# VectorE's order at the start of three MLPs: the first element's low parts between the second element's row statistics

## The chip, the cores and the metric

The kernel runs on one core of one Trainium2 chip. The core has five engines that run side by side and meet through semaphores: TensorE (matmuls, PE in the profile, with PEld for its weight loads), VectorE (DVE), ScalarE (ACT), GpSimd (POOL) and SyncE (SP, which issues the DMAs). The metric is the device time of one execution in microseconds (us). Lower is better.

## What is computed

The reference is a chain of four cross-attention layers over 4 batch elements of 512 tokens with 512 features each. Layers 0, 2 and 3 end in an MLP, and these three MLPs are what the change touches:

```python
h = norm(x) * scale + offset          # layer norm in L0 and L3, rms norm without offset in L2
h = gelu(h @ w1 + b1) @ w2 + b2       # 512 -> 2048 -> 512
x = x + h
```

Products are kept near float32 precision by splitting each operand into a rounded "high" part and the "low" rest, and adding three matmuls (high*high, high*low, low*high).

## The kernel before

The program is a row of stages, one after the other with a barrier of all engines between them: the two attentions of layer 0, its MLP (tag `l0m`), layers 1 and 2 with the second MLP (`l2m`), the attention of layer 3 and its MLP (`l3m`). One function, `mlp_stage`, makes all three MLPs. Each engine has its order of work written out by hand, and semaphores tie the orders together. The 2048 tokens are four elements c = 0 to 3 of four row tiles (128 tokens by 512) each. The hidden width is done in four blocks f of 512.

For each element the normalised rows are made, turned and split before the first matmuls can use them:

- VectorE, `moments(c)`: four `bn_stats` (L2459, one for each row tile), four `bn_aggr` (L2461), and then an add of eps to the variance (L2467; in the rms norm of `l2m` L2463 to L2465). ScalarE, `roots(c)`: the square root (L2403). VectorE, `scale_rows(c)`: a reciprocal (L2471) and four `tensor_scalar` that write the scaled rows (L2478, in `l2m` L2476); the last of them tells `rows_ready`.
- TensorE, `turn(c)`: waits for `rows_ready` and turns 16 blocks of 128x128 into PSUM (L2343).
- ScalarE, `turned_out(c)`: for each of four blocks k it writes the high part of the norm (L2412) and then the full value back to PSUM (L2413), and signals `scaled_ready`.
- VectorE, `lows(c)`: waits for each `scaled_ready` and subtracts high from full (L2486). TensorE's first matmuls of an element wait for these low parts.

Meanwhile GpSimd splits the first weight blocks: four casts and four subtractions for w1 (L2321, L2323), then the same for w2 (L2326, L2328). In `l2m` the rows come from DRAM: element c=1 is waited for by `rows_loaded[1]`, and w2 is loaded only when all four `scale_rows` are done.

VectorE's order at the start is `moments(0)`, `scale_rows(0)`, `moments(1)`, `lows(0)`, `scale_rows(1)`, `moments(2)`, `moments(3)`, `lows(1)`, `scale_rows(2)`, `scale_rows(3)`, and then the splits of the hidden blocks (`split_hidden`, L2507 and L2509) with `lows(2)` and `lows(3)` among them. TensorE's order is `turn(0)`, half of the first up product `ups(0,0)`, `turn(1)`, the other half, half of `ups(0,1)`, `turn(2)`, a quarter, `turn(3)`, the last quarter, `downs(0,0)`. From there on up and down products follow each other to the end of the stage. `link` counts VectorE's instructions on a semaphore and waits on it where a later instruction reads what an earlier one wrote.

Of the kernel before, what the change touches and what calls it, by code (L numbers as in the profile page):

```python
# [36 lines left out]
TPB = S // P  # L37
# [2202 lines left out]
def mlp_stage(n, tag, scale, offset, row, first, second, bias, activation, kind="layer", eps=1e-5, src_dram=None, kept=None, out_dram=None):  # L2240

    nc = n.nc
    with ExitStack() as mem:
# [9 lines left out]
        stats = n.sbuf(f"{tag}_stats", [P, B, TPB, 6], F32, mem)  # L2253
# [4 lines left out]
        rows_loaded = [n.sem(f"{tag}_rows_loaded{c}") for c in range(B)] if src_dram is not None else None  # L2258
# [12 lines left out]
        def element(c):  # L2271

            return (c + B - 1) % B if src_dram is not None else c

        def splits(f):

            return KT + f

        def turned_bank(c, k):

            return up[:, k, :] if c == 0 else down[:, k, :]
# [160 lines left out]
        @block.vector  # L2442
        def _(dve):
            links = [0]

            def link(instruction, wait=True):
                links[0] += 1
                instruction.then_inc(chain, 1)
                if wait:
                    dve.wait_ge(chain, links[0])  # L2450

            def source(c, j):
                return (rows[0], rows[1], rows[0], raw2)[c][:, j, :] if src_dram is not None else n.x[:, c * TPB + j, :]

            def moments(c):
                if src_dram is not None and c:
                    dve.wait_ge(rows_loaded[c], 16)
                for j in range(TPB):
                    link(dve.bn_stats(stats[:, c, j, :], source(c, j)), j == TPB - 1)  # L2459
                for j in range(TPB):  # L2460
                    link(dve.bn_aggr(mean_var[:, c, j, :], stats[:, c, j, :]), j == TPB - 1)  # L2461
                if kind == "rms":
                    link(dve.tensor_tensor(second_moment[:, c, :], mean_var[:, c, :, 0], mean_var[:, c, :, 0], ALU.mult))  # L2463
                    link(dve.tensor_tensor(second_moment[:, c, :], second_moment[:, c, :], mean_var[:, c, :, 1], ALU.add))
                    dve.tensor_scalar(second_moment[:, c, :], second_moment[:, c, :], eps, None, ALU.add).then_inc(variance_ready, 1)  # L2465
                else:
                    dve.tensor_scalar(second_moment[:, c, :], mean_var[:, c, :, 1], eps, None, ALU.add).then_inc(variance_ready, 1)  # L2467

            def scale_rows(c):
                dve.wait_ge(deviation_ready, c + 1)  # L2470
                link(dve.reciprocal(inverse[:, c, :], deviation[:, c, :]))  # L2471
                if c >= 2:
                    dve.wait_ge(tile_turned, KT * (c - 1))
                for j in range(TPB):
                    if kind == "rms":
                        last = dve.tensor_scalar(rows[c % 2][:, j, :], source(c, j), inverse[:, c, j:j + 1], None, ALU.mult)  # L2476
                    else:
                        last = dve.tensor_scalar(rows[c % 2][:, j, :], source(c, j), mean_var[:, c, j, 0:1],  # L2478
                                                 inverse[:, c, j:j + 1], ALU.subtract, ALU.mult)
                last.then_inc(rows_ready, 1)  # L2480

            def lows(c):
                for k in range(KT):
                    here = slice(c * S, (c + 1) * S)
                    dve.wait_ge(scaled_ready, c * KT + k + 1)
                    dve.tensor_tensor(norm_lo[:, k, here], turned_bank(c, k), norm_hi[:, k, here].bitcast(F32), ALU.subtract)\  # L2486
                        .then_inc(low_ready, 1)

            def split_w1(f):
                dve.wait_ge(raw1_loaded, 16 * (f + 1))  # L2490
                dve.tensor_copy(w1h[:, :, :], raw1[:, :, :]).then_inc(w1_high, 1)
                dve.wait_ge(w1_high, splits(f))
                dve.tensor_tensor(w1l[:, :, :], raw1[:, :, :], w1h[:, :, :].bitcast(F32), ALU.subtract).then_inc(w1_ready, 1)

            def split_w2(f):
                dve.wait_ge(raw2_loaded, 16 * (f + 1))
                dve.tensor_copy(w2h[:, :, :], raw2[:, :, :]).then_inc(w2_high, 1)
                dve.wait_ge(w2_high, splits(f))
                dve.tensor_tensor(w2l[:, :, :], raw2[:, :, :], w2h[:, :, :].bitcast(F32), ALU.subtract).then_inc(w2_ready, 1)

            def split_hidden(f, c, blocks=range(KT)):
                for m in blocks:
                    i = f * UPS + c * KT + m
                    dve.wait_ge(hidden_ready, i + 1)
                    if m == 0 and (f or c >= 2):
                        dve.wait_ge(down_done, f * DOWNS + (c - 1) * TPB)
                    dve.tensor_copy(hh[:, c % 2, m, :], hidden[:, i % 2, :]).then_inc(hidden_high, 1)  # L2507
                    dve.wait_ge(hidden_high, i + 1)
                    dve.tensor_tensor(hl[:, c % 2, m, :], hidden[:, i % 2, :], hh[:, c % 2, m, :].bitcast(F32),  # L2509
                                      ALU.subtract).then_inc(hidden_split, 1)  # L2510

            def add_downs(f, c):
                for j in range(TPB):
                    i, t = c * TPB + j, element(c) * TPB + j
                    if f == 0:
                        dve.wait_ge(bias_added, i + 1)
                    dve.wait_ge(down_done, f * DOWNS + i + 1)
                    dve.tensor_tensor(n.x[:, t, :], down[:, j, :], n.x[:, t, :], ALU.add).then_inc(down_added, 1)

            moments(0)  # L2520
            scale_rows(0)
            moments(1)
            lows(0)
            scale_rows(1)
            moments(2)
            moments(3)
            lows(1)
            scale_rows(2)
            scale_rows(3)
            split_hidden(0, 0)  # L2530
            split_hidden(0, 1, (0, 1))
            lows(2)
            split_hidden(0, 1, (2,))
            lows(3)
            split_hidden(0, 1, (3,))
            add_downs(0, 0)
            for f in range(FB):
                if f:
                    split_w2(f)
                    split_hidden(f, 0)  # L2540
                for c in range(0 if f else 1, B):
                    if c + 1 < B:
                        split_hidden(f, c + 1)
                    if f + 1 < FB and c == B - 2:
                        split_w1(f + 1)
                    add_downs(f, c)
# [96 lines left out]
```

## Time and profile before

| | us |
|---|---|
| three timed runs: median (lowest to highest) | 2775.24 (2771.02 to 2775.98) |
| the profiled execution, its own time | 2773.97 |
| its span in the trace | 2772.2 |
| TensorE busy in the span | 2636.9 (95%) |
| VectorE busy | 1441.9 (52%) |
| ScalarE busy | 790.8 (29%) |
| GpSimd busy | 389.1 (14%) |

Times in the rows are us from the start of the span. An engine's busy share is a mean over stages with different limits, so a change in one stage has to be read in that stage's rows. `l0m` begins at 743.9, `l2m` at 1814.6 and `l3m` at 2397.2.

### The profile page before, as it was taken

To read this page: it belongs to the slowest core of one execution; us is meant where nothing else is said; L and a number is where in the kernel's file an instruction comes from. 1 tells how busy PE (TensorE), PEld (TensorE's weight loads), DVE (VectorE), ACT (ScalarE), POOL (GpSimd) and SP (SyncE) were. 2 spreads that over 40 slices of the span, in tenths; PEclk is the share of its full clock that TensorE was granted. 3 is DMA by queue.
4 is the path that set the end of the run, shared out by engine and by line. 5 is a ranking of instruction groups with operands and counts; after the bars stand their busy time and mean duration, and the time that the engine had idled before them with its cause. 6 is when DMAs were issued, how large, how long until landed. Compare 5 with 4: busy or idle time off the path is not lost. (4 is left out here: it accounts for less than half of the span.)

```text
span 2772.2 us, 30411 instructions
## 1 busy us (share of the span) xinstructions
PE 2636.9 (95%) x12328; PEld 1926.2 (69%) x12328; DVE 1441.9 (52%) x2269; ACT 790.8 (29%) x1375; POOL 389.1 (14%) x282
## 2 busy tenths in 40 slices
PE   9999999999899999989999999979999889799999
PEld 7787778777678888745454454358888666578887
DVE  5456566645764443345445454375344586763443
ACT  4313332233231111215335353431111254321110
POOL 0000000000130000014334243431000310220000
PEclk9999999999999999999999999989999999999999
DMA  4101110110100000222212222120000100100001
GB/s 192 46 35 43 61 55 22 46 61 1 50 16 31 31 0 1 94 88 55 55 40 58 55 49 49 40 110 31 16 16 1 69 1 0 65 16 16 31 1 61
DMA packets 35605, 118.29 MB, mean 43 GB/s; under 512 B 8069, under 2 KB 8198, under 8 KB 25994
## 3 DMA queue, kind: packets, MB, share of 16 engines
q1 hardware_dynamic: 35466, 116.35, 12.7%
q8 instruction: 98, 1.61, 0.2%
q14 instruction: 41, 0.34, 0.0%
HBM read 81.18 MB, written 7.34 MB: 32 GB/s over the span
## 5 line engine op out<-in xcount | busy, mean ns | idle before, releaser
L1607 DVE TENSOR_REDUCE l_top<-l_slot 128x1 f32<-128x512 f32 x256 | 170.7, 679 | 203.4 <-PE l_slot L1409 202.8
L1558 ACT ACTIVATE l_weighed<-l_across 128x512 f32<-128x512 f32 (+1 forms) x320 | 183.6, 594 | 290.1 <-PE l_across L1433 286.7
L389 PE MATMUL l_wide<-l_key_map,l_norm 128*128 128x260 f32 x1024 | 235.3, 383 | 2.7 <-ACT l_norm L544 2.3
L389 PEld LDWEIGHTS l_wide<-l_key_map,l_norm 128*128 128x128 f32 x1024 | 191.8, 190 | 32.1 <-ACT l_norm L544 2.7
L1433 PE MATMUL l_across<-l_q_stack,l_k_stack 99*128 99x512 f32 (+1 forms) x320 | 192.2, 604 | 10.9 <-ACT l_weighed L1558 7.7
L1236 POOL TENSOR_TENSOR l_paired<-l_weighed 128x2048 f32<-128x2048 f32 x32 | 145.5, 4547 | 378.5 <-ACT l_weighed L1558 322.8
L725 DVE TENSOR_TENSOR x<-l_added,x 128x512 f32<-128x512 f32 x128 | 87.0, 687 | 80.7 <-PE l_added L131 60.6
L1433 PEld LDWEIGHTS l_across<-l_q_stack,l_k_stack 99*128 99x128 f32 (+1 forms) x320 | 57.6, 181 | 96.9 <-issue 65.6
L2421 ACT ACTIVATE l0m_hidden<-l0m_up,columns 128x512 f32<-128x512 f32 x64 | 44.2, 692 | 271.3 <-PE l0m_up L131 258.9
L2421 ACT ACTIVATE l3m_hidden<-l3m_up,columns 128x512 f32<-128x512 f32 x64 | 44.2, 692 | 270.9 <-PE l3m_up L131 258.6
L1409 PE MATMUL l_slot<-l_k_stack,l_q_stack 97*128 97x512 f32 x256 | 111.2, 434 | 10.4 <-DMA l_k_stack<-l_k_parts 5.8
L2421 ACT ACTIVATE l2m_hidden<-l2m_up,columns 128x512 f32<-128x512 f32 x64 | 44.2, 693 | 269.4 <-PE l2m_up L131 259.1
L129 PE MATMUL l_added<-l_value_map_hi,l_probs_T_hi 128*128 128x512 f32 x256 | 112.1, 438 | 6.9 <-DVE x L725 2.4
L129 PE MATMUL l2m_up<-l2m_norm_hi,l2m_w1h 128*128 128x512 f32 x256 | 101.1, 395 | 2.9 <-DVE l2m_norm_lo L2486 2.7
L129 PE MATMUL l3m_up<-l3m_norm_hi,l3m_w1h 128*128 128x512 f32 x256 | 100.6, 393 | 2.9 <-POOL l3m_w1l L2323 1.4
L129 PE MATMUL l0m_up<-l0m_norm_hi,l0m_w1h 128*128 128x512 f32 x256 | 100.7, 394 | 1.9 <-ACT l0m_hidden L2421 0.9
L130 PE MATMUL l_added<-l_value_map_lo,l_probs_T_hi 128*128 128x512 f32 x256 | 101.8, 398 | 0.0
L131 PE MATMUL l_added<-l_value_map_hi,l_probs_T_lo 128*128 128x512 f32 x256 | 101.4, 396 | 0.0
L130 PE MATMUL l2m_up<-l2m_norm_lo,l2m_w1h 128*128 128x512 f32 x256 | 100.6, 393 | 0.0
L131 PE MATMUL l2m_up<-l2m_norm_hi,l2m_w1l 128*128 128x512 f32 x256 | 100.5, 393 | 0.0
L131 PE MATMUL l0m_up<-l0m_norm_hi,l0m_w1l 128*128 128x512 f32 x256 | 99.9, 390 | 0.0
L129 PE MATMUL l2m_down<-l2m_w2h,l2m_hh 128*128 128x512 f32 x256 | 99.7, 389 | 0.2 <-DVE l2m_norm_lo L2486 0.2
(394 smaller groups left out, 5944.3 us busy)
## 6 DMA issues: line engine op xcount, KB each, us to landing
l_k_stack<-l_k_parts SPq DMA_DIRECT2D x192, 72.0 KB, 2.0
l_q_stack<-l_q_parts SPq DMA_DIRECT2D x192, 64.0 KB, 2.0
l_wk<-in_weights SPq DMA_DIRECT2D x9, 1024.0 KB, 4.8
l_wv<-in_weights SPq DMA_DIRECT2D x9, 1024.0 KB, 4.7
l_wo<-in_weights SPq DMA_DIRECT2D x9, 1024.0 KB, 4.8
l_wqT<-in_weights SPq DMA_DIRECT2D x8, 1024.0 KB, 6.9
l0m_raw<-in_weights SPq DMA_DIRECT2D x8, 1024.0 KB, 4.8
l2m_raw<-in_weights SPq DMA_DIRECT2D x8, 1024.0 KB, 4.8
```

The source lines that it names most:

```text
L129: pe.matmul(out, lh, rh, start=start, stop=False)
L130: pe.matmul(out, lh, rl, start=False, stop=False)
L131: return pe.matmul(out, ll, rh, start=False, stop=stop)
L389: last = pe.matmul(wide[:, j, 0:W], norm[:, k, at:at + P], key_map[:, k, b, :, :].rearrange("p h c -> p (h c)"), start=k == 0, stop=k == K ...
L725: dve.tensor_tensor(n.x[:, t, :], added[:, t % 2, :], n.x[:, t, :], ALU.add).then_inc(s["out_added"], 1)
L1236: pool.tensor_tensor(paired[:, :, :], weighed[:, first % RING, :, :], weighed[:, (first + 1) % RING, :, :], ALU.add)\
L1409: pe.matmul(slot[:, i % 2, :], q_stack[0:ROW + 1, g % 2, j, t * P:(t + 1) * P], k_stack[0:ROW + 1, g % 2, j, 0:S], start=True, stop=True). ...
L1433: pe.matmul(across[0:height(c), use % 2, :], k_stack[0:LAST, g % 2, j, keys_of(c)], q_stack[0:LAST, g % 2, j, :], start=True, stop=True).t ...
L1558: act.activation(weighed[0:height(c), (CHUNKS * g + c) % RING, j, :], across[0:height(c), use % 2, :], ACT.Exp)\
L1607: dve.tensor_reduce(top[:, t, j:j + 1], slot[:, i % 2, :], AX.X, ALU.max, negate=True).then_inc(s["top_ready"], 1)
L2421: act.activation(hidden[:, i % 2, :], up[:, m, :], activation, bias=n.col(bias, f * KT + m))\
```

## The change

It reorders VectorE's instructions in `mlp_stage`, and so in all three MLPs. The four `bn_stats` of `moments` become a function of their own, `bn(c, tiles)`, with the wait for the loaded rows. For element 1 two of them stay ahead of `lows(0)` and the other two go behind it, and with them the four `bn_aggr` and the eps add of `moments(1)`, which stood ahead of `lows(0)` before. No instruction is added or removed, and no other engine's order changes.

```diff
+            def bn(c, tiles=range(TPB)):
+                if src_dram is not None and c and 0 in tiles:
+                    dve.wait_ge(rows_loaded[c], 16)
+                for j in tiles:
+                    link(dve.bn_stats(stats[:, c, j, :], source(c, j)), j == TPB - 1)
+
             def moments(c):
-                if src_dram is not None and c:
-                    dve.wait_ge(rows_loaded[c], 16)
-                for j in range(TPB):
-                    link(dve.bn_stats(stats[:, c, j, :], source(c, j)), j == TPB - 1)
                 for j in range(TPB):
                     link(dve.bn_aggr(mean_var[:, c, j, :], stats[:, c, j, :]), j == TPB - 1)
...
+            bn(0)
             moments(0)
             scale_rows(0)
+            bn(1, (0, 1))
+            lows(0)
+            bn(1, (2, 3))
             moments(1)
-            lows(0)
             scale_rows(1)
+            bn(2)
             moments(2)
+            bn(3)
             moments(3)
             lows(1)
             scale_rows(2)
```

## Rows read from the trace of the kernel before

**Rows 1.** Busy times summed over 800:1095, 1865:2170, 2450:2768: length, then each engine.

```profile
sum 918.00, PE 918.00 PEld 760.10 DVE 385.68 ACT 115.70 POOL 42.34; mean PE 306.00 PEld 253.37 DVE 128.56 ACT 38.57 POOL 14.11
```

**Rows 2.** Chain of waits that ended last, in l3m: start, length, instruction.

```profile
2409.38 0.69 DVE l3m_norm_lo L2486
2410.19 3.85 DVE l3m_rows L2478 x4
...
2436.98 0.70 DVE l3m_norm_lo L2486
2437.72 1.11 PE l3m_down L2343 x4
```

**Rows 3.** Timeline of VectorE in l3m: start, length, instruction, [idle before <- releaser].

```profile
2397.21 2.47 DVE L2459 BATCH_NORM_STATS2 l3m_stats<-x 128x6 f32<-128x512 f32 x4 [0.93 <-PEq L110]
...
2400.13 0.17 DVE L2467 TENSOR_SCALAR l3m_second<-l3m_mean_var 128x4 f32<-128x4 f32 x1
...
2400.79 1.91 DVE L2478 TENSOR_SCALAR l3m_rows<-x,l3m_mean_var,l3m_inverse 128x512 f32<-128x512 f32 x4
...
2409.38 0.69 DVE L2486 TENSOR_TENSOR l3m_norm_lo<-l3m_up,l3m_norm_hi 128x512 fp32r<-128x512 f32 x1 [0.64 <-ACT l3m_up L2413]
2409.99 0.17 DVE L2471 RECIPROCAL l3m_inverse<-l3m_deviation 128x4 f32<-128x4 f32 x1
2410.19 3.85 DVE L2478 TENSOR_SCALAR l3m_rows<-x,l3m_mean_var,l3m_inverse 128x512 f32<-128x512 f32 x4
...
2416.87 0.27 DVE L2467 TENSOR_SCALAR l3m_second<-l3m_mean_var 128x4 f32<-128x4 f32 x1
...
2422.64 1.91 DVE L2478 TENSOR_SCALAR l3m_rows<-x,l3m_mean_var,l3m_inverse 128x512 f32<-128x512 f32 x4
```

**Rows 4.** Timeline of GpSimd in l3m.

```profile
2409.57 1.27 POOL L2323 TENSOR_TENSOR l3m_w1l<-l3m_raw,l3m_w1h 128x512 fp32r<-128x512 f32 x1
...
2415.82 1.29 POOL L2328 TENSOR_TENSOR l3m_w2l<-l3m_raw,l3m_w2h 128x512 fp32r<-128x512 f32 x1
...
2417.74 1.29 POOL L2328 TENSOR_TENSOR l3m_w2l<-l3m_raw,l3m_w2h 128x512 fp32r<-128x512 f32 x1
```

**Rows 5.** Timeline of TensorE in l3m.

```profile
2410.89 0.50 PE L129 MATMUL l3m_up<-l3m_norm_hi,l3m_w1h 128*128 128x512 f32 x1 [0.94 <-POOL l3m_w1l L2323]
...
2414.43 1.91 PE L2343 MATMUL l3m_down<-ident,l3m_rows 128*128 128x128 f32 x16
```

**Rows 6.** Timelines of GpSimd, VectorE and TensorE in l0m.

```profile
756.48 0.61 POOL L2326 CAST l0m_w2h<-l0m_raw 128x512 fp32r<-128x512 f32 x1
...
757.16 4.51 DVE L2478 TENSOR_SCALAR l0m_rows<-x,l0m_mean_var,l0m_inverse 128x512 f32<-128x512 f32 x4
...
761.73 1.97 PE L2343 MATMUL l0m_down<-ident,l0m_rows 128*128 128x128 f32 x16 [0.88 <-DVE l0m_rows L2478]
```

**Rows 7.** Timelines of VectorE, ScalarE and TensorE in l2m.

```profile
1821.90 2.47 DVE L2459 BATCH_NORM_STATS2 l2m_stats<-l2m_rows 128x6 f32<-128x512 f32 x4 [1.34 <-DMA l2m_rows<-l_rows_dram]
...
1825.78 0.70 ACT L2413 ACTIVATE l2m_up<-l2m_up,columns 128x512 f32<-128x512 f32 x1
...
1828.76 1.68 DVE L2476 TENSOR_SCALAR l2m_rows<-l2m_rows,l2m_inverse 128x512 f32<-128x512 f32 x4
...
1826.99 0.76 PE L129 MATMUL l2m_up<-l2m_norm_hi,l2m_w1h 128*128 128x512 f32 x1 [2.70 <-DVE l2m_norm_lo L2486]
...
1834.97 1.91 PE L2343 MATMUL l2m_down<-ident,l2m_rows 128*128 128x128 f32 x16
```

**Rows 8.** Windows: from:to, length, busy (instructions) of five engines, granted clock, DMA share, GB/s.

```profile
757.00:780.60 23.60, 21.38 (x107) 17.25 (x107) 23.15 (x51) 12.32 (x20) 7.41 (x8) 1.00 0.27 90
...
1827.00:1831.80 4.80, 4.80 (x11) 3.76 (x12) 4.76 (x11) 0.00 (x0) 0.38 (x1) 0.50 0.29 123
...
1837.20:1841.20 4.00, 4.00 (x19) 3.31 (x18) 2.80 (x7) 3.98 (x9) 0.00 (x0) 1.00 0.00 0
1841.20:1857.40 16.20, 15.55 (x83) 12.30 (x82) 15.83 (x28) 12.38 (x21) 7.67 (x8) 1.00 0.34 130
```

## The prediction, made before the changed kernel ran

> **What bounds the kernel now.** I read the busy times first: TensorE is busy in 95% of the span, so the question in each MLP is where TensorE still waits. Then came the busy times by stretch, which answer it: once the up and down products follow each other, TensorE is busy 918.00 of 918.00 us over the three MLPs [rows 1]. There a delay or a gain from the start of a stage is handed on in full to its end, and the barrier hands it on to the next stage. So only the start of each MLP counts, some 40 us (in l3m 2397.2 to 2437.7 [rows 2, 3]).
>
> The chain of waits says who sets that start. In l3m the chain is not on TensorE: it goes through the last subtraction of lows(0), then straight into scale_rows(1), on through VectorE's further work, and reaches TensorE again at turn(3), 2437.72 [rows 2]. The reader is to see that the gap between lows(0) and scale_rows(1) is on the path that sets the end, and that is where the change puts work. The timelines, read last, give the sizes. In l0m VectorE's stretch from lows(0) to the hidden splits is 23.15 of 23.60 us busy [rows 8], so there too VectorE's queue sets the pace.
>
> **What the change moves, l0m and l3m.** Nothing is added or removed. Two bn_stats, four bn_aggr and the eps add go from ahead of lows(0) to behind it.
>
> What it can gain: lows(0) may begin sooner. But its last subtraction starts only when ScalarE delivers the fourth block: it stands idle 0.64 us for that today [rows 3]. So the end of lows(0) does not move; only the first subtraction can. TensorE's first up products have no use for it either: the fourth block waits for GpSimd's w1 low part, 0.94 us at 2410.89 [rows 5]. Gain taken: nothing. The moved work was hidden by the waits on ScalarE; that cover is what is given up.
>
> What it costs: after lows(0) ends, VectorE must finish two bn_stats, the aggregates, the eps add, wait for ScalarE's root, and take the reciprocal before the first scaling. The same steps for element 0, with four bn_stats, take 2400.79 - 2397.21 = 3.58 us [rows 3]. Four bn_stats are about 2.5 of this, so two are 1.25, and the tail costs 3.58 - 1.25 = 2.33. Today the reciprocal starts at 2409.99 and the scaling at 2410.19, so 0.20 of it is there already. Net 2.13 us later, while GpSimd is out of the way.
>
> It is not. The four scalings take 1.91 us when GpSimd rests (2400.79, 2422.64) and 3.85 and 4.51 when it splits weights [rows 3, 6]. The eps add shows the same: 0.17 alone, 0.27 at 2416.87, where it ends at 2417.14, just behind the GpSimd subtraction that ends at 2417.11 [rows 3, 4]. So such a VectorE instruction waits for the GpSimd instruction under way, and the eps add, which stood beside waits until now, comes onto the path. Its place: (2400.13 - 2397.21) - 1.25 = 1.67 behind the start of the tail.
> - l3m: 2409.99 + 1.67 = 2411.66. GpSimd's subtraction ends at 2410.84 [rows 4]; undisturbed, a cast of 0.61 [rows 6] and a subtraction of 1.27 follow, some 2411.47 to 2412.75. The eps add falls into it and ends near 2412.78. The root and reciprocal take 2400.79 - 2400.13 - 0.17 = 0.49, so the scalings start at 2413.3, with a cast nearly over. Four scalings with two casts and two subtractions between them take 4.51 from the start of a subtraction (l0m); less about half a us for what is over of the first, 4.0. End 2417.3 against 2414.04: +3.3.
> - l0m: the tail starts at 756.96, the eps add at 758.6. GpSimd's cast of 756.48 and a subtraction end near 758.4, so it meets a cast and ends near 759.0; scalings from 759.5, 0.4 into a subtraction: 4.51 - 0.4 = 4.1. End 763.6 against 761.67: +2.0.
>
> The bounds of each: 1.9 (eps add free, scalings somewhat shorter) to 3.4 (2.13 and a whole GpSimd subtraction). I take the worked values.
>
> Here the Trainium skill, "SBUF — State Buffer", section "Who interferes with whom", says that VectorE and GpSimd share a port pair as an exclusive lock, held for a whole instruction, which `tensor_scalar` in a two-port mode needs. The 0.27 us row agrees. Without that rule the sum would be 2.13 twice; with it, that and up to one GpSimd instruction each.
>
> What is late next: rows_ready(1), so turn(1), now at 761.73 and 2414.43 [rows 5, 6]; and VectorE's moments(2), moments(3), lows(1) and the scalings behind them, which queue behind scale_rows(1). In both stages VectorE's queue is full, so the later start of the queue goes on to turn(3) unshortened. SyncE and GpSimd are passed by nothing: no DMA of these stages hangs on rows_ready there.
>
> **l2m.** Here lows(0) is late today: the rows of element 1 come by DMA, bn_stats starts at 1821.90 after 1.34 idle, and TensorE waits 2.70 us for the first low part, then runs at half clock (0.50, the 1.2 GHz level) [rows 7, 8]. After the change the two bn_stats end at 1823.15 and the subtractions follow ScalarE's pace, the last from 1826.5 (ScalarE's fourth block: 1825.78 + 0.70) to 1827.2. The tail is 2.33 and 0.4 for the two squares of the rms norm; GpSimd's w1 split is nearly over. Scalings from 1829.9 instead of 1828.76: VectorE +1.1. TensorE starts its up products 2.7 earlier, and turn(1) at about 1831.6 instead of 1834.97, 3.4 earlier; by that ScalarE delivers element 1 early, and the idle time of VectorE in lows(1), 4.00 - 2.80 = 1.2 [rows 8], goes. VectorE is then at 1.1 - 1.2 = -0.1, and from 1841.2 its queue is full again (15.83 of 16.20 [rows 8]), as is the w2 load, which waits for the last scaling. Sum -0.1; bounds +1.1 (the idle time stays) and -3.4 (TensorE's front counts in full).
>
> **The sum.** 2.0 + 3.3 - 0.1 = +5.2 us. Against the profiled execution: 2773.97 + 5.2 = 2779.2. The runs' median is 1.27 above that execution, so 2775.24 + 5.2 = 2780.4.
>
> **The rivals.**
> - *TensorE's clock.* In l0m TensorE's gap before turn(1) grows from 0.88 to about 2.8 us, in l3m from none to about 2.9. In l2m a gap of 2.70 was followed by 4.80 us at half clock [rows 7, 8]. If the same follows here and counts, each costs half of 4.8: +4.8, together +10.0, 2785.2. Against it: while TensorE is slow, VectorE's queue is late too and covers it; TensorE would have to end the second half of ups(0,0) later than ScalarE can free its banks. It decides from about 2.5 us of lost work on. "TensorE: Matmul & The Clock Gate" in the Trainium skill, "Part 1: The HAM clock gate", says that idleness halves the clock and activity gives it back; the 0.50 row agrees.
> - *TensorE's front decides in l2m.* Then its 3.4 us are kept: 2.0 + 3.3 - 3.4 = +1.9, 2777.1. For it: the 2.70 gap is the longest wait of the three starts. Against it: VectorE's full queue from 1841.2.
> - *Not slower: the later scalings escape GpSimd.* If the split is over when scale_rows(1) starts, the scalings take 1.91: l0m 2.13 - 2.60, l3m 2.13 - 1.94, so -0.5 + 0.2 - 0.1 = -0.4, 2774.8. It decides from the point where GpSimd ends before about 2412.4. Against it: GpSimd works until 2419.03 [rows 4].
> - *No effect.* The tail is absorbed somewhere that I don't see: 2775.2.
>
> **How the numbers follow.** Forecast 0.72, clock 0.10, front 0.08, escape 0.05, no effect 0.05. The likeliest case's own range is 2 x 1.9 - 0.1 = +3.7 to 2 x 3.4 + 0.2 = +7.0: 2778.9 to 2782.2. A measurement of this kernel tells about 0.2% from no change, 5.55 us, and the forecast of +5.2 (0.19%) lies just inside: of its 0.72 I put 0.42 within and 0.30 above. Slower: 0.30 + 0.10 = 0.40. Faster: 0.03, only if escape and front come together. Within: 0.57. For the range I add the scatter of the runs, 5 us from lowest to highest, and half of the way to the clock case above: 2775.0 to 2784.0.
>
> **What would show it.** Right: in the timelines of l0m and l3m the subtractions keep their end, then two bn_stats follow, and the scalings start 2.1 to 3.3 us later; turn(1) has a gap of 2 to 3 us; turn(3) is later by as much. In l2m TensorE's 2.70 gap is gone and turn(3) about where it was. Wrong: turn(3) in l0m or l3m not later, an eps add at 0.17 where I see it held, or half clock in turn(1) that moves turn(3) by more than the rows' start.

## The result and the profile after

The changed kernel ran at a median of 2779.97 us (2774.74 to 2786.70, 20 runs). The kernel before, run beside it, had 2772.74 us (20 runs, the same kernel that showed 2775.24 in its first three); one execution of it took 10457 us; it is left out of the ratio, not out of this median. The ratio of the two is 1.0023, 95% interval 1.0015 to 1.0031: slower, by 6.4 us on 2772.74 (4.2 to 8.6). The prediction was 2780.4 us, an effect of +5.2, with most of the chance on "within 0.2%". The measured effect, 0.23%, is just above that bound, and the interval (0.15% to 0.31%) reaches below it.

VectorE in the three starts of the changed kernel (start, length, instruction, idle before it); its eps add is now L2469, the scalings L2480 (L2478 in l2m), the low parts L2488:

```profile
757.03 0.69 DVE L2488 TENSOR_TENSOR l0m_norm_lo<-l0m_up,l0m_norm_hi 128x512 fp32r<-128x512 f32 x1 [0.65 <-ACT l0m_up L2413]
757.63 1.28 DVE L2459 BATCH_NORM_STATS2 l0m_stats<-x 128x6 f32<-128x512 f32 x2
...
759.36 0.37 DVE L2469 TENSOR_SCALAR l0m_second<-l0m_mean_var 128x4 f32<-128x4 f32 x1
...
760.22 4.04 DVE L2480 TENSOR_SCALAR l0m_rows<-x,l0m_mean_var,l0m_inverse 128x512 f32<-128x512 f32 x4
...
1820.29 3.03 DVE L2478 TENSOR_SCALAR l_rows<-l_rows,l2m_inverse 128x512 f32<-128x512 f32 x4
...
1832.66 1.68 DVE L2478 TENSOR_SCALAR l2m_rows<-l2m_rows,l2m_inverse 128x512 f32<-128x512 f32 x4
...
1841.02 2.48 DVE L2488 TENSOR_TENSOR l2m_norm_lo<-l2m_down,l2m_norm_hi 128x512 fp32r<-128x512 f32 x4
...
2412.06 0.69 DVE L2488 TENSOR_TENSOR l3m_norm_lo<-l3m_up,l3m_norm_hi 128x512 fp32r<-128x512 f32 x1 [0.65 <-ACT l3m_up L2413]
2412.67 1.28 DVE L2459 BATCH_NORM_STATS2 l3m_stats<-x 128x6 f32<-128x512 f32 x2
...
2414.40 1.18 DVE L2469 TENSOR_SCALAR l3m_second<-l3m_mean_var 128x4 f32<-128x4 f32 x1
...
2416.06 4.12 DVE L2480 TENSOR_SCALAR l3m_rows<-x,l3m_mean_var,l3m_inverse 128x512 f32<-128x512 f32 x4
...
2426.08 2.48 DVE L2488 TENSOR_TENSOR l3m_norm_lo<-l3m_down,l3m_norm_hi 128x512 fp32r<-128x512 f32 x4
```

Beside it, the last low part of lows(0) in l0m of the kernel before, whose scalings of [rows 6] follow at 757.16:

```profile
756.35 0.69 DVE L2486 TENSOR_TENSOR l0m_norm_lo<-l0m_up,l0m_norm_hi 128x512 fp32r<-128x512 f32 x1 [0.65 <-ACT l0m_up L2413]
```

GpSimd in l2m and l3m of the changed kernel:

```profile
1821.72 1.32 POOL L2323 TENSOR_TENSOR l2m_w1l<-l2m_raw,l2m_w1h 128x512 fp32r<-128x512 f32 x1
...
2414.26 1.29 POOL L2328 TENSOR_TENSOR l3m_w2l<-l3m_raw,l3m_w2h 128x512 fp32r<-128x512 f32 x1
```

TensorE's turn(1) in l0m and l3m of the changed kernel:

```profile
764.32 2.45 PE L2343 MATMUL l0m_down<-ident,l0m_rows 128*128 128x128 f32 x16 [2.79 <-DVE l0m_rows L2480]
...
2420.23 2.87 PE L2343 MATMUL l3m_down<-ident,l3m_rows 128*128 128x128 f32 x16 [2.87 <-DVE l3m_rows L2480]
```

The clock that TensorE was granted over these two (from:to, length, busy time of five engines, clock):

```profile
764.32:766.77 2.45, 2.45 (x17) 2.45 (x18) 2.42 (x5) 1.75 (x3) 1.08 (x1) 0.77 0.24 33
2420.23:2423.10 2.87, 2.87 (x17) 2.87 (x18) 2.80 (x10) 2.17 (x4) 1.70 (x2) 0.66 0.16 23
```

The reader is to see, beside [rows 3, 5, 6], the tail standing where [rows 2] had scale_rows(1): two bn_stats begin as the last low part ends, and the scalings come 2.50 us (l0m) and 3.31 us (l3m) behind its end, where they came 0.12 us behind it before. In l3m the eps add is held for 1.18 us and ends at 2415.58, just behind GpSimd's subtraction that ends at 2415.55. TensorE's gap before turn(1) is 2.79 us in l0m (0.88 before) and 2.87 in l3m (none before), and part of turn(1) then runs at the lower of the two clock levels: 0.77 and 0.66 granted, where 1.00 is 2.4 GHz and 0.50 is 1.2 GHz.

The start of downs(0,0), TensorE's first down product, in l0m and l3m, of the kernel before:

```profile
789.68 0.39 PE L129 MATMUL l0m_down<-l0m_w2h,l0m_hh 128*128 128x512 f32 x1
...
2441.89 0.39 PE L129 MATMUL l3m_down<-l3m_w2h,l3m_hh 128*128 128x512 f32 x1
```

and of the changed kernel:

```profile
791.09 0.39 PE L129 MATMUL l0m_down<-l0m_w2h,l0m_hh 128*128 128x512 f32 x1
...
2447.04 0.39 PE L129 MATMUL l3m_down<-l3m_w2h,l3m_hh 128*128 128x512 f32 x1
```

Because the stages begin at slightly different times in each execution, the traces are compared by stage: us from the stage's first bn_stats to the end of scale_rows(1), to the end of the last low part of element 3, and to the start of downs(0,0). All are worked out from the timelines of VectorE and TensorE, to 0.01 (757.03 and so on above, less 744.57, 1816.32 and 2399.89, where the stages of this trace begin; 743.89, 1814.57 and 2397.21 in the first trace of before).

| kernel | l0m | l2m | l3m |
|---|---|---|---|
| before | 17.78 / 47.31 / 45.79 | 15.86 / 45.61 / 44.07 | 16.83 / 46.38 / 44.68 |
| changed | 19.69 / 49.17 / 46.52 | 18.01 / 46.33 / 44.77 | 20.29 / 49.77 / 47.15 |
| new order in l2m alone | 17.79 / 47.35 / 46.30 | 18.00 / 46.32 / 44.75 | 17.01 / 46.59 / 43.94 |
| new order in l0m, l3m alone | 19.68 / 49.15 / 46.53 | 15.67 / 43.99 / 42.44 | 20.20 / 49.68 / 47.03 |
| all four bn_stats behind | 21.12 / 50.59 / 47.95 | 19.20 / 47.52 / 46.71 | 20.73 / 50.21 / 47.58 |
| old order, split held | 15.19 / 45.01 / 42.36 | 15.70 / 44.01 / 42.46 | 15.44 / 46.85 / 45.82 |
| new order, split held | 17.36 / 47.21 / 44.57 | 17.00 / 45.31 / 44.42 | 17.07 / 48.47 / 47.42 |
| new order, TensorE filled | 19.70 / 49.17 / 47.57 | 18.05 / 46.37 / 44.80 | 19.71 / 49.20 / 47.53 |
| old order, split gated | 15.19 / 44.69 / 43.63 | 15.68 / 43.99 / 42.44 | 15.51 / 45.37 / 42.73 |
| before, l2m filled | 17.79 / 47.34 / 44.71 | 15.90 / 44.21 / 42.66 | 17.00 / 46.57 / 45.01 |
| before, second trace | 17.81 / 47.38 / 44.75 | 15.88 / 45.55 / 44.01 | 17.02 / 46.59 / 46.37 |
| before, third trace | 17.79 / 47.36 / 44.72 | 15.87 / 45.66 / 44.12 | 16.87 / 46.45 / 46.26 |
| gated, l2m filled | 15.19 / 44.72 / 42.08 | 15.70 / 44.01 / 42.48 | 15.46 / 45.29 / 42.68 |

The third figure is the one that sets the end: from the start of downs(0,0) to the stage's last instruction it is 327.28 to 327.30 us in l0m and l3m of all thirteen traces (327.29 to 327.44 in l2m). The last low part is not: from it to the stage's end it is 324.6 to 327.1 us. So a low part that is later by some time need not make the stage longer by as much.

### The profile page after: what moved, and what is told of

It is laid out like the page before. It is cut to its first block and busy times, and to the rows that moved or that the text cites. A ratio compares the mean times of both kernels' runs of the same rounds, so it can differ in the third digit from the quotient of the medians.

```text
span 2777.3 us, 30411 instructions
## 1 busy us (share of the span) xinstructions
PE 2638.5 (95%) x12328; PEld 1926.9 (69%) x12328; DVE 1442.3 (52%) x2269; ACT 791.9 (29%) x1375; POOL 395.3 (14%) x282
## 5 line engine op out<-in xcount | busy, mean ns | idle before, releaser
L2421 ACT ACTIVATE l2m_hidden<-l2m_up,columns 128x512 f32<-128x512 f32 x64 | 44.2, 693 | 271.0 <-PE l2m_up L131 265.6
L2421 ACT ACTIVATE l3m_hidden<-l3m_up,columns 128x512 f32<-128x512 f32 x64 | 44.2, 692 | 270.1 <-PE l3m_up L131 264.8
L2421 ACT ACTIVATE l0m_hidden<-l0m_up,columns 128x512 f32<-128x512 f32 x64 | 44.2, 692 | 270.1 <-PE l0m_up L131 264.4
L130 PE MATMUL l0m_up<-l0m_norm_lo,l0m_w1h 128*128 128x512 f32 x256 | 100.3, 392 | 0.0
L130 PE MATMUL l3m_up<-l3m_norm_lo,l3m_w1h 128*128 128x512 f32 x256 | 100.1, 391 | 0.0
L131 PE MATMUL l3m_up<-l3m_norm_hi,l3m_w1l 128*128 128x512 f32 x256 | 100.1, 391 | 0.0
```

Source lines behind the costliest of these rows:

```text
L130: pe.matmul(out, lh, rl, start=False, stop=False)
L131: return pe.matmul(out, ll, rh, start=False, stop=stop)
L2421: act.activation(hidden[:, i % 2, :], up[:, m, :], activation, bias=n.col(bias, f * KT + m))\
```

## The experiments

**The change in parts.** The new order in l2m alone (the lines that this replaces are not shown):

```diff
+            if src_dram is not None:
                 bn(1, (0, 1))
                 lows(0)
                 bn(1, (2, 3))
                 moments(1)
                 scale_rows(1)
+            else:
+                bn(1)
+                moments(1)
+                lows(0)
+                scale_rows(1)
```

> The new order in l2m alone, the old one in l0m and l3m. The tail theory (the added time is the two bn_stats, aggregates, eps add and root between lows(0) and scale_rows(1), on the path in l0m and l3m) expects these two stages as before: 17.8 and 16.8 us from the first bn_stats to the end of scale_rows(1), +-0.3. In l2m it expects scale_rows(1) 1.1 us later, or up to 2.2 if a GpSimd instruction catches one of scale_rows(0), and the last lows(3) within -0.4 to +0.8 us of before; in all 0 us, ratio 1.000 (0.999 to 1.001). The rival that TensorE's earlier front in l2m counts expects -3.4 us, ratio 0.9988.

Measured 1.0018 (1.0005 to 1.0030): slower, where 0 was expected, and the rival's gain did not come. scale_rows(1) and the last low part of l0m and l3m are as before in its trace; l2m is 0.7 later at the last low part and at downs(0,0). The same condition turned round gives the other part:

> The new order in l0m and l3m, the old one in l2m. The tail theory expects the whole cost here: scale_rows(1) ends 1.9 to 3.5 us later behind the first bn_stats in each of the two, together +4 to +7 us, ratio 1.0015 to 1.0025, as the changed kernel. The rival that the slowdown comes from l2m (there scale_rows(1) ended 2.15 us later in the changed kernel's trace) expects no more than half of that, +3 us or less, ratio below 1.0011.

Measured 1.0020 (1.0007 to 1.0033), as expected, with 1.9 and 3.4 us at scale_rows(1). The two parts together are 1.0038, more than the whole's 1.0023, but each interval is 3.5 us wide on either side, so the times don't say how the whole is shared out between the stages. What stood out was in l2m, where the old order ran and ended at 43.99 instead of 45.61.

**One step further.**

```diff
-            bn(1, (0, 1))
             lows(0)
-            bn(1, (2, 3))
+            bn(1)
             moments(1)
```

> A further step of the same change: all four bn_stats of element 1 behind lows(0), in all three MLPs, none ahead of it. The tail theory expects the tail longer by two bn_stats, 1.25 us, in each: against the changed kernel +1.2 each in l0m and l3m and up to +1.2 in l2m, so against before +7.5 to +10.5 us, ratio 1.0027 to 1.0038. A rival, that the cost is GpSimd's interference with the eps add and the scalings and not the length of the tail, expects no further step beyond a random +-1.3 us in each stage: +4 to +7.5, ratio 1.0015 to 1.0027.

Measured 1.0035 (1.0021 to 1.0049), +9.7 us. VectorE in l0m of this kernel:

```profile
757.91 2.46 DVE L2459 BATCH_NORM_STATS2 l0m_stats<-x 128x6 f32<-128x512 f32 x4
...
760.83 0.56 DVE L2469 TENSOR_SCALAR l0m_second<-l0m_mean_var 128x4 f32<-128x4 f32 x1
...
761.87 4.10 DVE L2480 TENSOR_SCALAR l0m_rows<-x,l0m_mean_var,l0m_inverse 128x512 f32<-128x512 f32 x4
```

Two more bn_stats in the tail put the last low part 1.42, 1.19 and 0.44 us behind the changed kernel's in the three stages. In l3m the step is small because the eps add was held 0.52 here and 1.18 there. So in the traces the delay follows the tail's length; the times alone don't part the two kernels, whose intervals overlap.

**GpSimd out of the way, in both orders.**

```diff
             pool.wait_ge(raw2_loaded, 16)
+            if src_dram is None:
+                pool.wait_ge(rows_ready, 2)
             for k in range(KT):
                 pool.tensor_copy(w2h[:, k, :], raw2[:, k, :]).then_inc(w2_high, 1)
```

> The old order, but in l0m and l3m GpSimd begins its w2 split only when scale_rows(1) is done (it waits for rows_ready 2), so it no longer stands in the way of the four scalings. The tail theory, in which GpSimd lengthens what is on VectorE's path, expects the scalings of element 1 at 1.9 us in l0m (4.51 before) and 2.3 in l3m (3.85 before), and part of that given back by eps adds of elements 2 and 3 that now meet the split (0 to 1.3 us each): together -2 us (-4 to 0), ratio 0.9993 (0.9986 to 1.0000). A rival, that rows_ready(1) isn't what sets the end in these stages, expects scalings as short and lows(3) as late as before: 0 us, ratio 1.000.

> The new order with GpSimd's w2 split held back in l0m and l3m until scale_rows(1) is done. The tail theory expects that both parts of the cost can be told apart: the scalings of element 1 at 1.9 us and the eps add of element 1 at 0.17, so scale_rows(1) ends 17.4 us (l0m) and 17.0 us (l3m) after the first bn_stats, which is 2.1 and 1.5 us behind the old order with the same hold (15.2 and 15.4): the bare tail, without GpSimd. Later eps adds may meet the split, 0 to 1.3 us each. Against before: +1 to +5 us, ratio 1.0004 to 1.0018. The rival that the cost is GpSimd's interference expects no difference from the old order with the hold, ratio 0.9994.

VectorE in l0m and l3m, old order, split held:

```profile
756.82 1.91 DVE L2480 TENSOR_SCALAR l0m_rows<-x,l0m_mean_var,l0m_inverse 128x512 f32<-128x512 f32 x4
...
2404.33 2.46 DVE L2480 TENSOR_SCALAR l3m_rows<-x,l3m_mean_var,l3m_inverse 128x512 f32<-128x512 f32 x4
...
2409.62 1.22 DVE L2469 TENSOR_SCALAR l3m_second<-l3m_mean_var 128x4 f32<-128x4 f32 x1
...
2413.67 1.05 DVE L2469 TENSOR_SCALAR l3m_second<-l3m_mean_var 128x4 f32<-128x4 f32 x1
```

VectorE in l0m and l3m, new order, split held:

```profile
759.51 1.91 DVE L2482 TENSOR_SCALAR l0m_rows<-x,l0m_mean_var,l0m_inverse 128x512 f32<-128x512 f32 x4
...
2412.21 0.17 DVE L2471 TENSOR_SCALAR l3m_second<-l3m_mean_var 128x4 f32<-128x4 f32 x1
...
2412.86 1.92 DVE L2482 TENSOR_SCALAR l3m_rows<-x,l3m_mean_var,l3m_inverse 128x512 f32<-128x512 f32 x4
```

Old order 0.9994 (0.9983 to 1.0005), so no gain clear of the noise; new order 1.0011 (1.0000 to 1.0022). With GpSimd held back the four scalings of l0m take 1.91 where [rows 6] had 4.51, and what is left between the two orders is the bare tail: scale_rows(1) ends 17.36 - 15.19 = 2.17 us later in l0m and 17.07 - 15.44 = 1.63 in l3m; downs(0,0) starts 2.21 and 1.60 later. The gain of the hold is partly given back in l3m: with the old order two later eps adds are held for 1.22 and 1.05.

**TensorE's gap filled.**

```diff
             ups(0, 0, (0, 1))
+            if src_dram is None:
+                for i in range(20):
+                    pe.transpose(down[:, i % KT, :P], n.ident[:, :], n.ident[:, :])
             turn(1)
```

> The new order, with 20 needless transposes of the identity on TensorE between the first half of ups(0,0) and turn(1) in l0m and l3m, into banks that turn(1) overwrites, so that its gap of 2.8 and 2.9 us there is filled. The tail theory expects nothing from it: lows(1) had no idle time in the changed kernel, so VectorE's queue covers a slow turn(1); scale_rows(1) and lows(3) as in the changed kernel +-0.3, ratio to before 1.0015 to 1.0031. The clock rival (the gap brings half clock, and that counts) expects turn(1) at 1.97 us and lows(3) earlier by up to 2.4 us in each, -2 to -5 us against the changed kernel, ratio below 1.0014.

TensorE in l0m of this kernel, and VectorE's lows(1) there:

```profile
762.00 2.35 PE L2382 MATMUL l0m_down<-ident 128*128 128x128 f32 x20
764.92 1.97 PE L2343 MATMUL l0m_down<-ident,l0m_rows 128*128 128x128 f32 x16 [0.58 <-DVE l0m_rows L2483]
```

```profile
770.77 2.47 DVE L2491 TENSOR_TENSOR l0m_norm_lo<-l0m_down,l0m_norm_hi 128x512 fp32r<-128x512 f32 x4
```

The granted clock in l0m of this kernel, over turn(1) and from turn(3) to downs(0,0):

```profile
764.92:766.89 1.97, 1.97 (x17) 1.97 (x18) 1.97 (x4) 1.27 (x2) 1.08 (x1) 1.00 0.00 0
```

```profile
784.53:792.73 8.20, 6.54 (x28) 5.02 (x29) 4.92 (x8) 8.20 (x13) 0.00 (x0) 0.79 0.01 2
```

Measured 1.0029 (1.0018 to 1.0040). turn(1) is back at 1.97 us, full clock, and the last low part of l0m ends at 49.17 as without it. In l3m it ends 0.57 earlier, more than the 0.3 allowed, but scale_rows(1), which stands ahead of turn(1), already ends 0.58 earlier there. So the half clock behind the longer gap (2.45 and 2.87 us for turn(1) above) is real and hidden by VectorE's queue: the clock rival falls in the form in which it was stated. What filling the gap did is put the half clock elsewhere: from turn(3) to downs(0,0) TensorE was granted 0.79 here and needed 8.20 us (8.15 in l3m), and downs(0,0) starts 1.05 and 0.38 us later than in the changed kernel.

**Two states of l2m.** The changed kernel's row 1820.29 shows what the trace of before did not: the four scalings of element 0 at 3.03 us, the last one ending behind GpSimd's subtraction of 1821.72 (1.32 long). Four kernels that have the old order in l2m and an edit elsewhere (the new order in l0m and l3m alone, the split held, the split gated, and the last one of this section) show such a start, and all end at 44.0. To find out what this is worth, TensorE's gap was filled under the old order, and the kernel before was traced twice more:

```diff
             turn(0)
+            if src_dram is not None:
+                for i in range(14):
+                    pe.transpose(down[:, i % KT, :P], n.ident[:, :], n.ident[:, :])
             ups(0, 0, (0, 1))
```

> The kernel before once more, for its trace. The theory of two states in l2m expects one of two: four scalings of element 0 at 2.0 us, TensorE's gap 2.7 us, half clock behind it, lows(3) at 45.6; or scalings at 3.0 us (a GpSimd cast caught one), a gap of 1.5 us, full clock, lows(3) at 44.0. l0m and l3m as in the first trace: scale_rows(1) ends at 17.8 and 16.8 to 17.0 us.

> The kernel before a third time, for the same question: which of the two states of l2m it shows, 45.6 with half clock or 44.0 with full clock; anything between them speaks against two states.

> The old order, with 14 needless transposes of the identity on TensorE between turn(0) and ups(0,0) in l2m alone, into banks that turn(1) overwrites. In the trace of before TensorE stood idle there for 2.70 us and then ran at half clock, lows(1) waited 1.2 us, and lows(3) ended 45.6 us behind the first bn_stats; with the old order and a gap of 1.51 and 1.54 us (the two runs with the old order in l2m) the clock was full, lows(1) did not wait, and it ended at 44.0. The theory that half clock cost the old order 1.6 us in l2m, and that the new order's 46.3 is the longer tail there too, expects lows(3) at 44.0 to 44.5 here and 0 to -1.6 us in all, ratio 0.9994 to 1.0000. The rival that 1.6 us is scatter of another kind (the row loads) expects the clock full and lows(3) anywhere from 44 to 45.6 all the same.

The second trace of before (2778.61 us), VectorE, TensorE, and the windows of turn(0) and behind the gap (length, five engines, clock):

```profile
1821.72 2.03 DVE L2476 TENSOR_SCALAR l_rows<-l_rows,l2m_inverse 128x512 f32<-128x512 f32 x4
```

```profile
1830.20 0.76 PE L129 MATMUL l2m_up<-l2m_norm_hi,l2m_w1h 128*128 128x512 f32 x1 [2.72 <-DVE l2m_norm_lo L2486]
```

```profile
1823.80:1827.48 3.68, 3.68 (x16) 3.28 (x16) 2.46 (x4) 2.52 (x5) 3.52 (x5) 0.50 0.96 399
...
1830.15:1834.95 4.80, 4.75 (x11) 3.80 (x12) 4.76 (x11) 0.00 (x0) 0.44 (x1) 0.50 0.30 125
```

The same for the kernel with the old order in l2m and the new one in l0m and l3m:

```profile
1819.46 3.03 DVE L2478 TENSOR_SCALAR l_rows<-l_rows,l2m_inverse 128x512 f32<-128x512 f32 x4
```

```profile
1827.72 0.47 PE L129 MATMUL l2m_up<-l2m_norm_hi,l2m_w1h 128*128 128x512 f32 x1 [1.51 <-DVE l2m_norm_lo L2488]
```

```profile
1822.50:1826.21 3.71, 3.67 (x16) 3.27 (x16) 3.52 (x9) 2.52 (x5) 3.55 (x5) 0.50 0.69 283
...
1827.89:1832.69 4.80, 4.80 (x22) 3.97 (x22) 4.76 (x11) 0.63 (x2) 0.23 (x1) 1.00 0.48 195
```

All three traces of before have the free scalings (2.02 and 2.03), the gap of 2.7, half clock and 45.55 to 45.66. With the scalings at 3.03 the gap is 1.51, the clock full (22 matmuls in the window instead of 11), and the stage's start is 1.6 us shorter although scale_rows(0) is 1.0 longer. In neither kernel did the gap bring the half clock: turn(0), ahead of it, runs at 0.50 in both. In the kernel before the clock is still at 0.50 over the products behind the gap; in the other it is back at 1.00. TensorE filled, and the scalings free (2.02):

```profile
1830.43 2.24 PE L2381 MATMUL l2m_down<-ident 128*128 128x128 f32 x14
1833.37 0.47 PE L129 MATMUL l2m_up<-l2m_norm_hi,l2m_w1h 128*128 128x512 f32 x1 [0.70 <-DVE l2m_norm_lo L2489]
```

```profile
1833.32:1838.12 4.80, 4.75 (x21) 3.94 (x22) 4.76 (x11) 0.00 (x0) 0.45 (x1) 1.00 0.30 126
```

Full clock and 44.21, as the theory has it. The time of this kernel, 1.0008 (0.9997 to 1.0019), did not show the gain: its interval meets what was expected only between 0.9997 and 1.0000. Whether one and the same kernel takes both states is not shown: all three traces of before have free scalings, and each of the other kernels was traced once. The rival that each kernel has a state of its own, set by its other edits, stands untested.

**Better than both.** The hold lost part of its gain to eps adds, so each pair of the w2 split got its own gate, with the old order:

```diff
             for k in range(KT):
+                if src_dram is None:
+                    gate, count = ((rows_ready, 2), (variance_ready, 3), (variance_ready, 4), (low_ready, 2 * KT + 1))[k]
+                    pool.wait_ge(gate, count)
                 pool.tensor_copy(w2h[:, k, :], raw2[:, k, :]).then_inc(w2_high, 1)
```

> The old order, and in l0m and l3m each of the four pairs of GpSimd's w2 split begins behind an event that leaves VectorE some 2 us without such instructions: scale_rows(1) done, the eps add of element 2 done, that of element 3 done, and the first low part of element 2. The tail theory expects scalings of element 1 of 1.9 and 2.4 us, all eps adds of elements 2 and 3 near 0.17, and lows(3) 2.3 us (l0m) and 1.4 us (l3m) earlier than before: -4 us (-5.5 to -2), ratio 0.9986 (0.998 to 0.9993). The rival that another wait takes the place (the w2 split is now late for downs(0,0)) expects downs(0,0) to start on GpSimd's last subtraction and 0 us or slower.

GpSimd and VectorE in l0m of this kernel:

```profile
760.95 0.61 POOL L2329 CAST l0m_w2h<-l0m_raw 128x512 fp32r<-128x512 f32 x1 [3.01 <-DVE l0m_rows L2481]
...
763.52 0.61 POOL L2329 CAST l0m_w2h<-l0m_raw 128x512 fp32r<-128x512 f32 x1 [0.59 <-DVE l0m_second L2470]
...
780.08 0.61 POOL L2329 CAST l0m_w2h<-l0m_raw 128x512 fp32r<-128x512 f32 x1 [11.57 <-DVE l0m_norm_lo L2489]
```

```profile
758.54 1.92 DVE L2481 TENSOR_SCALAR l0m_rows<-x,l0m_mean_var,l0m_inverse 128x512 f32<-128x512 f32 x4
...
763.29 0.17 DVE L2470 TENSOR_SCALAR l0m_second<-l0m_mean_var 128x4 f32<-128x4 f32 x1
```

Measured 2768.69 us, 0.9983 (0.9973 to 0.9993): the four casts start behind their gates (the third, not shown, at 766.51 behind the next eps add), and the scalings of element 1 in l0m and the eps adds of elements 2 and 3 in both stages run at their free lengths (in l3m those scalings still take 2.53, beside the w1 split). The rival of the late split falls: downs(0,0) starts 6.9 us behind the end of the split in l0m (43.63 against 36.77 from the stage's first bn_stats). With the filled gap of l2m besides:

> The gated split of l0m and l3m with the old order, and TensorE's gap in l2m filled by 14 needless transposes besides. If half clock in l2m is what some executions of the old order pay (1.6 us), lows(3) ends at 44.0 to 44.3 us in l2m here, and the whole is 0 to 1.6 us below the gated kernel: -5 to -6.5 us against before, ratio 0.9977 to 0.9983 (interval +-0.001). If the filling has a cost of its own, the ratio is above 0.9985.

2767.93 us, 0.9977 (0.9968 to 0.9986), 6.4 us below before. Its interval overlaps the gated kernel's, and both traces show l2m at 44.0, so what the filling adds is not shown.

## Why the prediction came out as it did

- *The end of lows(0) does not move, and nothing is gained there.* Right: it ends 13.15 us behind the first bn_stats of l0m in both kernels, and 12.86 in l3m.
- *The tail, 2.13 us net.* Right: 2.17 in l0m with GpSimd held back, and 1.63 in l3m, where the old order's first scaling still meets the w1 split (2.46 for the four instead of 1.91).
- *GpSimd holds the eps add and the scalings.* Right in place and nearly in size: the eps add was held 1.18 us in l3m and 0.37 in l0m, and scale_rows(1) ended 3.46 and 1.91 later against the forecast 3.3 and 2.0; the 3.46 lies just over the bound of 3.4. The exclusive lock of the Trainium skill ("SBUF — State Buffer", "Who interferes with whom") agrees with 2415.55 and 2415.58.
- *VectorE's queue carries it on to turn(3).* Right: turn(3) starts 1.84 us later in l0m and 3.37 in l3m, and the last low part ends 1.86 and 3.39 later.
- *From turn(3) on, nothing.* Missed. downs(0,0) starts only 0.73 us later in l0m and 2.47 in l3m, because TensorE's way from turn(3) to downs(0,0) is shorter in the changed kernel. These windows show it; the kernel before in l0m and l3m:

```profile
781.41:789.68 8.27, 6.54 (x29) 5.00 (x29) 4.99 (x8) 8.27 (x14) 0.00 (x0) 0.79 0.01 2
2433.80:2441.89 8.09, 6.57 (x28) 5.09 (x29) 4.81 (x8) 8.09 (x13) 0.00 (x0) 0.79 0.00 0
```

The changed kernel in the same two places, and l3m in the second trace of before:

```profile
783.93:791.09 7.16, 5.17 (x29) 3.99 (x29) 4.50 (x7) 7.16 (x12) 0.00 (x0) 1.00 0.01 2
2439.85:2447.04 7.19, 5.20 (x29) 3.98 (x29) 4.49 (x7) 7.19 (x12) 0.00 (x0) 1.00 0.00 0
```

```profile
2436.95:2446.54 9.59, 8.06 (x29) 6.14 (x29) 5.66 (x9) 9.08 (x14) 0.00 (x0) 0.64 0.00 0
```

At full clock this stretch takes 7.2 us here, with part of it at half clock 8.1 to 9.6, and that much later downs(0,0) starts. The prediction asked about the clock only at turn(1), where it is hidden, though the last row of [rows 2] has four blocks of turn(3) at 1.11 us (0.66 on the chain of the changed kernel). And its example for turn(1), the gap of 2.70 in l2m, doesn't show a fall: turn(0), ahead of that gap, was at 0.50 already.

- *l2m, -0.1.* Mis-sized: +0.7. In the one trace of the new order with free scalings (new order, split held) scale_rows(1) ends 1.1 later, as forecast, and the last low part at 45.31, 0.3 before the 45.6 of before (downs(0,0) 0.35 later). But in the four other traces of the new order in l2m a GpSimd subtraction catches scale_rows(0): scale_rows(1) ends 2.15 later in the changed kernel, the last low part at 46.33, and downs(0,0) starts 0.70 later. The forecast took the free scalings of its one trace for granted. And it booked what the half clock of that trace cost (1.2 us of idle time in lows(1) there, 1.6 by the runs) to the old order for good: where the old order keeps full clock it ends at 44.0 and 44.2, so that like with like the new order costs 46.3 - 44.0 = 2.3 or 45.3 - 44.2 = 1.1 (2.3 and 1.8 at downs(0,0)). The row of the half clock was there to see, and what it was worth was worked out only as a rival for l0m and l3m.
- *The sum.* By the last low parts the two profiled executions differ by 1.86 + 0.72 + 3.39 = 6.0 us. By the starts of downs(0,0), which set the ends, they differ by 0.73 + 0.70 + 2.47 = 3.9, and the changed kernel differs from the second and third trace of before by 3.3 each. The forecast was 5.2, and the timed ratio says 6.4 (4.2 to 8.6). So the times show the sign and the traces the place; 2.5 to 3.1 us of the timed effect are not found in the starts of these traces. The three traced executions of before, 2773.97, 2778.61 and 2776.52 us, were all longer than the medians of its larger sets (2772.74 to 2773.92), so its starts may be shorter in most others; that is not shown.
- *The chances.* "Within 0.2%" had 0.57 and "slower" 0.40; it came out slower by 0.23%. That the time itself, 2779.97, lies 0.4 below the forecast is luck: the first three runs of before, on which it was built, had a median 2.5 above that of all twenty, and by the medians the effect came out 2.0 above the forecast one.

Why the new order in l2m alone timed at +5.0 us (1.4 to 8.3) when its trace shows +0.7 there is open: how often executions of before take the state that ends at 44.0 was not counted beyond three traces, and none of these took it. Effects of this size also stand beside a larger scatter from code that no kernel here changes: between the end of l0m and the first bn_stats of l2m the thirteen traces took 694.4 to 703.9 us.

## What to carry to other kernels

Before work is moved behind a wait, ask whose wait covered it: statistics that filled VectorE's time while ScalarE delivered were free there and cost their full length behind it, plus whatever the longer tail meets on GpSimd. Where two engines hold each other up, here a gate for each pair of the slack engine's instructions gained 4.7 us, where reordering the busy one lost 6.4. A gain that rests on a clock state or on one caught instruction needs more than one trace of the kernel before. And follow a delay to the instruction from which the rest of the stage has a fixed length, here the first down product: at the last low part the delay came out as 6.0 us, where 3.9 reached the ends.

## What the runs showed of the hardware that was not expected

- A later start made a stage shorter. In l2m of the kernel with the new order in l0m and l3m alone, a start that was 1.0 us late (scalings 3.03 instead of 2.02) left a gap of 1.51 us; the early start of before left 2.7. turn(0), ahead of the gap, ran at 0.50 in both. Behind the short gap the clock was at 1.00 and 22 matmuls ran in 4.8 us; behind the long one it was still at 0.50, and 11 ran.
- Where the half clock falls decides what it costs. From turn(3) to downs(0,0) the 26 starts of l0m and l3m took 6.81 to 7.19 us at a granted clock of 1.00 (15 of them) or 8.09 to 9.62 at 0.64 to 0.81 (11). In the six whose turn(1) had run slow behind a gap of 2.79 us or more (2.45 to 3.39 us; the changed kernel, the new order in l0m and l3m alone, all four bn_stats behind) this stretch was at full clock; in the two whose gap was filled, and in both of the first trace of before, it was at 0.79. A fall needs no long wait: in l0m of that first trace the clock is at 1.00 from 778.60 to 784.20, TensorE waits at most 1.03 us at a time in it, ahead of the blocks of turn(3), and the last of these blocks then runs at half clock (1.12 us where the first took 0.63). In the second trace the same blocks have waits of up to 1.08 us and the clock stays at 1.00. Why it falls in one execution and not in the other is not shown.
- GpSimd's first cast in l2m sits on an edge: it starts 4.65 to 4.75 us behind the first bn_stats in the traces with scalings of 3.03 to 3.07, and 4.79 to 4.96 in those with free ones (2.02 and 2.03).
- The scatter of one kernel's times goes with its mean granted clock. Of the 82 executions of before that were timed beside the experiments, the ten under 2770 us had 0.986 to 0.988 and the five over 2780 had 0.980 or 0.981.
